# A two-layer graph kernel: TensorE's middle parts as loops, and another wait ahead of each adjacency transfer

## The chip, the cores and the metric

The kernel runs on all 8 cores of one Trainium2 chip. Every core computes 1,024 of the 8,192 output rows by itself; there is no exchange between cores. The metric is the device time of the slowest core in microseconds, and the time of a kernel is the median over several executions.

## The reference

What matters of the computation, with N = 8192 rows and 128 features:

```python
h = relu(layernorm(x))
a = (adj == 1)                                   # [N, N], int32 in memory
x = x + ((a @ h) / a.sum(axis=1)) @ W0.T + b0    # layer 0
h = relu(layernorm(x))                           # layer 1, attention
wh = h @ W1
e = leaky(wh @ a1 + (wh @ a2).T)                 # masked where adj <= 0
x = x + elu(softmax(e) @ wh)
```

Layer 1 of a core's 1,024 rows needs layer 0 of all 8,192 rows, so each core reads the whole adjacency matrix: 8192 x 8192 int32, 268 MB.

## The kernel before

**Tiling.** The adjacency matrix is read in 256 steps of 1 MB, a [128 x 2048] int32 tile each. 16 steps make a part of four 128-row tiles of layer 0. `parts` lists 13 whole parts (0 to 12, `WHOLE` = 13) and then smaller ones, of 2, 2, 2, 1, 1, 1, 1, 1, 1 tiles, so that little is left to do behind the last byte. Parts 2 and 3 (steps 32 to 63, `OWN_STEPS`) are the core's own rows, whose mask is packed into `bits` as well.

**One step g.** SyncE (SP) issues the DMA into slot g % 6 of `adj_in` (line 358). VectorE (DVE) compares the tile with 1.0 and writes `eq`, a ring of four fp16 tiles (line 700, `equal`). TensorE (PE) does 16 matmuls of eq against `h` into `agg_ps` (line 975, `aggregate`). In the own steps ScalarE (ACT) also reads the tile (line 429, `gate`).

**What lets a DMA go.** Before the DMA of step g, SP waits at line 353 (a call of `eq_wait`) for the comparison of step g - 6 while g < 40, and of step g - 4 from step 40 on (`IN_FLIGHT`); and for the gate of step g - 6 where that is an own step (line 355). A comparison in turn waits for its DMA and for the matmuls of step g - 4 (`eq_used`, ring of four).

**Work of a part that lies beside the steps.** At step 0 of part p ACT copies the four sums of part p - 1 out of PSUM (`take_sums`, line 440). After the comparison of step 1 DVE adds them to x and takes the layer-norm statistics (`residual`, lines 722 to 736), then the next comparisons, `shift_of_x1` and `logits` follow. POOL adds the bias b0 (line 385).

**Layer 1.** A unit n is one 128-column tile of the attention of all own rows: DVE makes a mask and a weight tile `prob` (`unpack`, `weights`, lines 816 and 828), PE does 8 fp32 matmuls, two passes each, into `strip_ps` (line 1012, `attend`). `units_at` puts six units in each of parts 4 to 9 (steps 6, 8, 10, 12, 14, 15), four in each of parts 10 to 12 (steps 6, 9, 12, 15), 16 behind them. `spread_u` (line 1000) spreads the row logits, at step 5 of parts 3 and 4.

Each engine's instructions are written out in full: all parts are unrolled in Python, on TensorE too. The order on each engine is fixed by this program, and semaphores that only count up tie the engines together.

Of the kernel before, what the change touches and what calls it, by code (L numbers as in the profile page):

```python
# [26 lines left out]
P = 128  # L27
# [3 lines left out]
OWN_FIRST = 2  # L31
# [17 lines left out]
def two_layer_gnn(nc, x, adj, rows, out):  # L49
# [21 lines left out]
    ADJ_RING, EQ_RING, GT_RING, PROB_RING, Y_RING = 6, 4, 2, 2, 4  # L71
    IN_FLIGHT = {0: ADJ_RING, 40: 4}
    X_BEFORE = {0: [2], 2: [3], 4: [4]}
# [39 lines left out]
    assert n == (WHOLE - 1) * TJ  # L113
    SINGLE = N - TJ
    for at in [(HALF, 5), (HALF, 6), (HALF, 7), (HALF + 1, 1), (HALF + 1, 5), (HALF + 1, 7),
               (HALF + 2, 5), (HALF + 2, 7), (HALF + 3, 3), (HALF + 4, 1),
               (HALF + 4, 3), (SINGLE, 3), (SINGLE + 1, 3), (SINGLE + 2, 3)]:
        units_at[at] = [n]
        n += 1
# [7 lines left out]
    CENTER_AT = (HALF + 2, 6)  # L127
    MIDDLE = OWN_TILES // 2

    ctx = ExitStack()  # L130
    with ctx:  # L131
        def sb(name, shape, dt):
            return ctx.enter_context(nc.sbuf_tensor(name, shape, dt))
# [47 lines left out]
        log_var = sb("log_var", [P, TJ], F32)  # L181
        cst = sb("cst", [P, 7], F32)
        w1_wide = sb("w1_wide", [P, D + 1], F32)
        h_sums = sb("h_sums", [P, JT], F32)
# [87 lines left out]
        h_made = sem("h_made")  # L272
        eq_made = sem("eq_made")
        eq_used = sem("eq_used")
        gt_made = sem("gt_made")
        pair_made = sem("pair_made")
        bits_made = sem("bits_made")
        agg_done = sem("agg_done")
        agg_taken = sem("agg_taken")
        xb_made = sem("xb_made")  # L280
        x1_made = sem("x1_made")
# [44 lines left out]

        def eq_wait(engine, g, piece=0):

            engine.wait_ge(eq_made, g + len([e for e, _ in LATE_PIECES if e < g]) + piece + 1)

# [3 lines left out]
        @block.sync  # L334
        def _(sp):
            def load_x(q):

                n, first = X_PARTS[q] * TJ, 2 + sum(X_PARTS[:q]) * TJ
                if q == 0:
                    n, first = 2 + n, 0  # L340
                sp.dma_start(head[:, first:first + n, :].rearrange("p t d -> p (t d)"),
                             x[first * D * P:(first + n) * D * P].rearrange("(p f) -> p f", p=P)
                             ).then_inc(x_loaded[q], 16)

            load_x(0)
            sp.dma_start(row_s[:], rows).then_inc(row_loaded, 16)
            load_x(1)
            for g in range(STEPS):
                for q in X_BEFORE.get(g, []):
                    load_x(q)  # L350
                limit = min(n for first, n in IN_FLIGHT.items() if g >= first)
                if g >= ADJ_RING:
                    eq_wait(sp, g - limit, len(cuts_of(g - limit)) - 2)
                    if own_steps_upto(g - ADJ_RING):
                        sp.wait_ge(gt_made, own_steps_upto(g - ADJ_RING))
                for i, (lo, hi) in enumerate(zip(cuts_of(g), cuts_of(g)[1:])):
                    loaded = adj_loaded[g % ADJ_RING] if i == 0 else piece_loaded[g, i]
                    sp.dma_start(adj_in[:, g % ADJ_RING, lo:hi], adj[g][:, lo:hi]).then_inc(loaded, 16)
            for b in range(STRIP_BANKS):
                lo, hi = strip_tiles(b)  # L360
                sp.wait_ge(out_made, b + 1)
                sp.dma_start(out[:, lo:hi, :], rest_own[:, lo:hi, :]).then_inc(out_stored, 16)
            sp.wait_ge(out_stored, 16 * STRIP_BANKS)
# [28 lines left out]
        def _(act):  # L392
# [39 lines left out]
            def take_sums(p):  # L432
                if p >= 1:
                    act.wait_ge(x1_made, 2 * p)
                for k in range(parts[p][1]):
                    if k < parts[p][1] - 1:
                        act.wait_ge(agg_done, sum(n - 1 for _, n, _ in parts[:p]) + k + 1)
                    else:
                        act.wait_ge(eq_used, step0[p + 1])
                    nc.scalar.activation(agg_raw[:, k, :], agg_ps[:, bank_of(p, k), 0:HW],  # L440
                                         ACT.Copy).then_inc(agg_taken, 1)

# [136 lines left out]
            for p in range(1, N):  # L579
                x1_at, norm_at, logit_at, u_at = phases(p)  # L580
                for s in range(parts[p][2]):
# [16 lines left out]
                    if s == LATE_PROJECT and parts[p - 1][0] >= LATE:  # L598
                        scale_rows(p - 1)
                    if s == u_at and p - 1 in OWN_BLOCKS:  # L600
                        row_factors(p - 1 - OWN_FIRST)
                    if (p, s) == TURN_AT:
# [13 lines left out]
        def _(dve):  # L616
# [74 lines left out]
            def equal(g, pieces=(0,)):  # L691
# [4 lines left out]
                for i in pieces:  # L696
                    part = slice(cuts_of(g)[i], cuts_of(g)[i + 1])
                    if i > 0:
                        dve.wait_ge(piece_loaded[g, i], 16)
                    nc.vector.tensor_scalar(eq[:, g % EQ_RING, part], adj_in[:, g % ADJ_RING, part], 1.0, None,  # L700
                                            ALU.is_equal).then_inc(eq_made, 1)

# [105 lines left out]
            def unpack(n):  # L808
# [5 lines left out]
                if n >= PROB_RING:  # L814
                    dve.wait_ge(prob_made, n - PROB_RING + 1)
                nc.vector.tensor_scalar(mask[:, slot].bitcast(I32), bits[:, :, e, :].bitcast(I32), TJ - 1 - k, 0x01010101,  # L816
# [117 lines left out]
        def _(pe):  # L934
# [17 lines left out]
            def aggregate(p, s):  # L952
# [12 lines left out]
                for i in range(tiles):  # L965
                    if s == 0 and first_tile + i >= TJ:
                        pe.wait_ge(agg_taken, tile_before(first_tile + i) + 1)
                    for k in range(columns):
# [33 lines left out]

            def attend(n, tiles=range(OWN_TILES)):
                pe.wait_ge(y_made, part_of_tile(n) + 1)
                if n < UNITS - 2:
                    pe.wait_ge(prob_made, n + 1)
                for i in tiles:
                    if n == UNITS - 2 and i % MIDDLE == 0:
                        pe.wait_ge(prob_made, n + i // MIDDLE + 1)
                    if n == UNITS - 1 and i % PER_BANK == 0:  # L1010
                        pe.wait_ge(prob_made, n + 1 + i // PER_BANK + 1)
                    mm = nc.tensor.matmul(strip_out(i), prob[:, n % PROB_RING, i * P:(i + 1) * P], y[:, y_of(n), :],  # L1012
                                          start=(n == 0 and i % PER_BANK == 0), stop=(n in (LATE - 1, UNITS - 1)),
# [3 lines left out]
                if i == OWN_TILES - 1:  # L1017
                    mm.then_inc(prob_used, 1)

            def turn_own(b):  # L1020
# [20 lines left out]
            def turn_late(k):  # L1041
# [5 lines left out]
                if k >= 1:  # L1047
                    pe.wait_ge(y_made, p)
                nc.tensor.transpose(late_turn, y[:, y_of(LATE + k), 0:D] if p < FINAL else final_normed[:], ident[:]).then_inc(late_turned, 1)
# [26 lines left out]
            spread_wa()  # L1076
            for p in range(1, N):
                for s in range(parts[p][2]):
                    aggregate(p, s)
                    if s == phases(p)[3] and p - 1 in OWN_BLOCKS:  # L1080
                        spread_u(p - 1 - OWN_FIRST)
                    if parts[p - 1][0] >= LATE and s == LATE_TURN:
# [61 lines left out]
```

## Time and profile before

| | |
|---|---|
| median of 3 runs | 842.27 us (837.41 to 844.35) |
| profiled execution, its own time | 838.54 us |
| its span, slowest core (core 5) | 836.8 us |
| spans of the eight cores | 827.8 to 836.8 us |
| PE busy | 654.7 us, 78% |
| DVE busy | 567.8 us, 68% |
| ACT busy | 209.1 us, 25% |
| DMA of the core | 274.17 MB, mean 328 GB/s |
| granted TensorE clock | 0.97 of full speed |

Times are microseconds on the slowest core. Busy shares are means over the whole span; "DMA share" of a stretch is the mean busy share of the core's 16 DMA engines. A row of a group of instructions gives its line, engine, output and input names, count, busy time, mean duration in ns, and the idle time of its engine just before it with what ended that.

### The profile page before, as it was taken

Reading aid. Unit: us, or ns where it says so; the run is one execution under the profiler, and the core shown is the slowest. Engines: PE = TensorE matmul, PEld = TensorE weight load, DVE = VectorE, ACT = ScalarE, POOL = GpSimd, SP = SyncE. Lnnn points to the kernel's source line nnn. Section 1 sums busy time; section 2 is a strip of 40 time slices with the busy share of each in tenths; the row PEclk is TensorE's granted clock in tenths of the full one; section 3 lists DMA queues with packets and bytes.
Section 4 is the critical chain, followed back from the end, with each engine's and each line's share of the span. In section 5 each row is a group of like instructions: output and inputs, shape, how many; then the busy total and the mean of one; then the engine's idle time right before and its main releaser. Section 6 shows DMA issues by size and latency. Waiting matters only on the chain. (4 is left out here: it accounts for less than half of the span.)

```text
span 836.8 us, 13614 instructions; the slowest of 8 cores (827.8 to 836.8 us)
## 1 busy us (share of the span) xinstructions
PE 654.7 (78%) x5440; PEld 545.7 (65%) x5440; DVE 567.8 (68%) x1133; ACT 209.1 (25%) x443; POOL 25.8 (3%) x31
## 2 busy tenths in 40 slices
PE   4897657657668887897988888877776879878896
PEld 3786545445457776675867767666665758657686
DVE  6875648576676867667676676757656577767767
ACT  5783107668520200102010010200102020112222
POOL 0001000000000000000000000000000000200000
PEclk9999998999999999999999989999999999999999
DMA  8999999999999999999999999999999999999992
GB/s 264 331 338 341 338 337 338 336 331 322 336 340 333 337 337 335 326 337 330 336 331 335 342 335 337 321 338 343 329 336 331 340 342 333 319 337 343 342 349 101
DMA packets 38513, 274.17 MB, mean 328 GB/s; under 512 B 4273, under 2 KB 4658, under 8 KB 5554
## 3 DMA queue, kind: packets, MB, share of 16 engines
q1 hardware_dynamic: 38450, 273.30, 97.1%
q8 instruction: 43, 0.70, 0.3%
q14 instruction: 20, 0.16, 0.1%
HBM read 272.76 MB, written 0.52 MB: 327 GB/s over the span
## 5 line engine op out<-in xcount | busy, mean ns | idle before, releaser
L975 PE MATMUL agg_ps<-h,eq 128*128 128x258 f16 x4032 | 508.2, 281 | 158.2 <-DVE eq L700 152.2
L975 PEld LDWEIGHTS agg_ps<-h,eq 128*128 128x128 f16 x4032 | 391.6, 100 | 261.6 <-DVE eq L700 187.9
L700 DVE TENSOR_SCALAR eq<-adj_in 128x2048 f16<-128x2048 int32 (+1 forms) x259 | 315.2, 1218 | 225.6 <-DMA adj_in<-in_adj 213.8
L1012 PE MATMUL strip_ps<-y,prob 128*128 128x129 f32 x1024 | 125.0, 275 | 2.1 <-DVE prob L828 1.6
L1012 PEld LDWEIGHTS strip_ps<-y,prob 128*128 128x128 f32 x1024 | 119.4, 192 | 3.4 <-issue 1.8
L440 ACT ACTIVATE agg_raw<-agg_ps 128x258 f32<-128x258 f32 x63 | 23.7, 387 | 366.5 <-PE agg_ps L975 365.1
L828 DVE SCALAR_TENSOR_TENSOR prob<-r_row,g_col,mask 128x1024 f32<-128x1024 f32 (+3 forms) x67 | 82.7, 1236 | 4.2 <-issue 1.2
L429 ACT ACTIVATE gt<-adj_in,cst 128x2048 uint8<-128x2048 int32 x32 | 63.3, 1998 | 47.7 <-DMA adj_in<-in_adj 47.6
L385 POOL TENSOR_TENSOR head<-head,a_and_b 128x512 f32<-128x512 f32 x16 | 20.1, 1261 | 689.3 <-DVE head L727 629.2
L727 DVE SCALAR_TENSOR_TENSOR head<-agg_raw,scale_deg,head 128x128 f32<-128x128 f32 x126 | 36.8, 347 | 1.5
L456 ACT ACTIVATE log_var<-mean_var,cst 128x4 f32<-128x4 f32 (+2 forms) x21 | 6.3, 299 | 121.1 <-DVE mean_var L736 121.1
L468 ACT ACTIVATE y<-head,shift,rstd 128x128 f32<-128x128 f32 x63 | 26.6, 486 | 16.3 <-DVE shift L640 16.2
L407 ACT ACTIVATE normed<-head,shift,rstd 128x128 f32<-128x128 f32 x64 | 26.3, 484 | 0.0
L816 DVE TENSOR_SCALAR mask<-bits 128x256 int32<-128x256 int32 x64 | 18.2, 286 | 2.3 <-ACT r_row L531 2.3
L742 DVE TENSOR_REDUCE h_sums<-h 128x4 f32<-128x1028 f16 x16 | 19.5, 1217 | 0.0
L489 ACT ACTIVATE y<-y 128x128 f32<-128x128 f32 x60 | 19.3, 388 | 0.0
L804 DVE CUSTOM_DVE_ANT_0 junk<-y,wa_row 128x128 f32<-128x128 f32 x63 | 15.0, 287 | 5.4 <-ACT y L468 5.4
L631 DVE BATCH_NORM_STATS2 stats<-head 128x6 f32<-128x128 f32 x64 | 13.1, 277 | 6.6 <-DMA head<-in_x 6.5
L708 DVE SCALAR_TENSOR_TENSOR gt<-gt 128x256 int32<-128x256 int32 x32 | 13.4, 420 | 3.5 <-ACT gt L429 3.5
L940 PE MATMUL strip_ps<-ident,normed 128*128 128x128 f32 x64 | 11.4, 307 | 5.5 <-ACT normed L407 5.5
L733 DVE BATCH_NORM_STATS2 stats<-head 128x6 f32<-128x128 f32 x63 | 14.3, 282 | 0.7
L940 PEld LDWEIGHTS strip_ps<-ident,normed 128*128 128x128 f32 x64 | 8.0, 155 | 8.3 <-ACT normed L407 8.3
(118 smaller groups left out, 214.6 us busy)
## 6 DMA issues: line engine op xcount, KB each, us to landing
adj_in<-in_adj SPq DMA_DIRECT2D x254, 1024.0 KB, 11.3
head<-in_x SPq DMA_DIRECT2D x3, 1024.0 KB, 18.4
adj_in<-in_adj SPq DMA_DIRECT2D x3, 512.0 KB, 8.6
head<-in_x SPq DMA_DIRECT2D x1, 640.0 KB, 5.8
head<-in_x SPq DMA_DIRECT2D x1, 512.0 KB, 7.5
adj_in<-in_adj SPq DMA_DIRECT2D x2, 256.0 KB, 7.8
out_rows<-adj_in SPq DMA_DIRECT2D x2, 192.0 KB, 1.9
out_rows<-adj_in SPq DMA_DIRECT2D x1, 128.0 KB, 1.9
```

The source lines that it names most:

```text
L385: nc.gpsimd.tensor_tensor(xs[:, e * TJ:(e + 1) * TJ, :], xs[:, e * TJ:(e + 1) * TJ, :], b_s.unsqueeze(1).broadcast_to([P, TJ, D]), ALU.add ...
L407: last = nc.scalar.activation(normed[:, c % 2, k, :], xs[:, j, :], ACT.Identity, bias=shift[:, j:j + 1], scale=rstd[:, j:j + 1])
L429: nc.scalar.activation(gt[:, n % GT_RING].rearrange("p k f -> p (k f)"), adj_in[:, g % ADJ_RING], ACT.Sign, bias=gate_bias).then_inc(gt_ma ...
L440: nc.scalar.activation(agg_raw[:, k, :], agg_ps[:, bank_of(p, k), 0:HW], ACT.Copy).then_inc(agg_taken, 1)
L468: last = nc.scalar.activation(y[:, y_of(j), 0:D], xs[:, j, :], ACT.Relu, bias=shift[:, j:j + 1], scale=rstd[:, j:j + 1])
L700: nc.vector.tensor_scalar(eq[:, g % EQ_RING, part], adj_in[:, g % ADJ_RING, part], 1.0, None, ALU.is_equal).then_inc(eq_made, 1)
L727: last = nc.vector.scalar_tensor_tensor(out=xs[:, j, :], in0=sums[:, k, low:low + D], scalar=scale_deg[:, k:k + 1], in1=xs[:, j, :], op0=A ...
L742: nc.vector.tensor_reduce(h_sums[:, js], h[:, js, HIGH:LOW + D], AX.X, ALU.add)
L828: nc.vector.scalar_tensor_tensor(out=prob[:, slot, own], in0=r_row[:, own], scalar=g_col[:, n:n + 1], in1=mask[:, slot].rearrange("p b f - ...
L940: mm = nc.tensor.transpose(turn_bank[c % 2][:, k * P:(k + 1) * P], normed[:, c % 2, k, :], ident[:])
L975: mm = nc.tensor.matmul(agg_ps[:, bank, 0:HW], rows, h[:, j, 0:HW], start=first, stop=last)
L1012: mm = nc.tensor.matmul(strip_out(i), prob[:, n % PROB_RING, i * P:(i + 1) * P], y[:, y_of(n), :], start=(n == 0 and i % PER_BANK == 0), s ...
```

## The change

**TensorE.** Parts 1 to 3 become a hardware loop of three rounds over one body, part 4 stands by itself, parts 5 to 9 are a loop of five rounds, parts 10 to 12 a loop of three. A body holds one part, written out. As a loop's wait must be against the same value in every round, the waits inside become credits: `take_one` waits for a semaphore to reach 1 and then takes 1 away with an instruction of its own. That holds for `eq_ready` (16 per part), `agg_free` (4), `prob_made` (one per unit), `y_made` (one per part). In the loops the row of `y` that a unit multiplies is computed in a register (`pe.snap`).

**The other engines** feed these credits. As `eq_ready` no longer counts up, each comparison of steps 16 to 249 is followed on DVE by a memset of one column (`tick`), which adds to `eq_made` for SP. ACT adds one small activation per part after the four copies of `take_sums`, for parts 0 to 11. `unpack(n)` now waits for the matmuls of unit n - 2 and not for its own earlier product. `spread_u(0)` and `row_factors(0)` move from step 5 of part 3 to step 1 of part 4.

**SyncE.** Each adjacency DMA from step 6 waits for the comparison of step g - 6, the one that frees its slot. From step 72 it waits as well for the landing of step g - 3. The limit of four from step 40 is gone.

```diff
--- before.py
+++ after.py
@@ -69,7 +69,6 @@
     ADJ_RING, EQ_RING, GT_RING, PROB_RING, Y_RING = 6, 4, 2, 2, 4
-    IN_FLIGHT = {0: ADJ_RING, 40: 4}
     X_BEFORE = {0: [2], 2: [3], 4: [4]}
...
@@ -112,6 +111,10 @@
     SINGLE = N - TJ
+
+    def units_in(p):
+        return [s for s in range(CHUNKS) if (p, s) in units_at]
+
     for at in [(HALF, 5), (HALF, 6), (HALF, 7), (HALF + 1, 1), (HALF + 1, 5), (HALF + 1, 7),
...
@@ -126,6 +129,16 @@
     MIDDLE = OWN_TILES // 2
+    SPREAD_AT = {(OWN_BLOCKS[-1] + 1, 1): 0, (OWN_BLOCKS[-1] + 1, 5): 1}
+    FAST = units_in(OWN_BLOCKS[-1] + 2)
+    SLOW = units_in(WHOLE - 1)
+    SLOW_FROM = next(p for p in range(WHOLE) if units_in(p) == SLOW)
+    assert all(units_in(p) == FAST for p in range(OWN_BLOCKS[-1] + 1, SLOW_FROM))
+    assert all(units_in(p) == SLOW for p in range(SLOW_FROM, WHOLE))
+    LOOPED = range(CHUNKS, WHOLE * CHUNKS)
+    UNITS_LOOPED = (WHOLE - 1) * TJ
+    LIMIT, LIMIT_FROM = 3, OWN_STEPS[-1] + 9
+    LAST_SLOT_WAIT = STEPS - 1 - ADJ_RING
 
...
@@ -180,6 +193,7 @@
+        tick = sb("tick", [P, STEPS + WHOLE], F32)
@@ -271,12 +285,14 @@
+        eq_ready = sem("eq_ready")
+        agg_free = sem("agg_free")
@@ -324,9 +340,19 @@
 
-        def eq_wait(engine, g, piece=0):
-
-            engine.wait_ge(eq_made, g + len([e for e, _ in LATE_PIECES if e < g]) + piece + 1)
+        def take_one(pe, credit):
+
+            pe.wait_ge(credit, 1)
+            pe.sem_inc(credit, -1)
+
+        def eq_wait(pe, g, piece=0):
+
+            if g < CHUNKS:
+                pe.wait_ge(eq_made, g + 1)
+            elif g in LOOPED:
+                take_one(pe, eq_ready)
+            else:
+                pe.wait_ge(eq_ready, g - LOOPED[-1] + len([e for e, _ in LATE_PIECES if e < g]) + piece)
 
...
@@ -348,9 +374,10 @@
                     load_x(q)
-                limit = min(n for first, n in IN_FLIGHT.items() if g >= first)
                 if g >= ADJ_RING:
-                    eq_wait(sp, g - limit, len(cuts_of(g - limit)) - 2)
+                    sp.wait_ge(eq_made, g - ADJ_RING + 1)
+                    if g >= LIMIT_FROM:
+                        adj_wait(sp, g - LIMIT)
                     if own_steps_upto(g - ADJ_RING):
...
@@ -437,8 +464,10 @@
                         act.wait_ge(eq_used, step0[p + 1])
-                    nc.scalar.activation(agg_raw[:, k, :], agg_ps[:, bank_of(p, k), 0:HW],
-                                         ACT.Copy).then_inc(agg_taken, 1)
+                    copied = nc.scalar.activation(agg_raw[:, k, :], agg_ps[:, bank_of(p, k), 0:HW], ACT.Copy)
+                    copied.then_inc(agg_free if p < WHOLE - 1 else agg_taken, 1)
+                if p < WHOLE - 1:
+                    nc.scalar.activation(tick[:, STEPS + p:STEPS + p + 1], eps, ACT.Copy).then_inc(agg_taken, TJ)
 
...
@@ -597,8 +626,8 @@
                         scale_rows(p - 1)
-                    if s == u_at and p - 1 in OWN_BLOCKS:
-                        row_factors(p - 1 - OWN_FIRST)
+                    if (p, s) in SPREAD_AT:
+                        row_factors(SPREAD_AT[p, s])
                     if (p, s) == TURN_AT:
...
@@ -698,7 +727,9 @@
                     nc.vector.tensor_scalar(eq[:, g % EQ_RING, part], adj_in[:, g % ADJ_RING, part], 1.0, None,
-                                            ALU.is_equal).then_inc(eq_made, 1)
+                                            ALU.is_equal).then_inc(eq_made if g < CHUNKS else eq_ready, 1)
+                if CHUNKS <= g <= LAST_SLOT_WAIT:
+                    nc.vector.memset(tick[:, g:g + 1], 0.0).then_inc(eq_made, 1)
 
...
@@ -812,7 +843,7 @@
                 if n >= PROB_RING:
-                    dve.wait_ge(prob_made, n - PROB_RING + 1)
+                    dve.wait_ge(prob_used, n - PROB_RING + 1)
                 nc.vector.tensor_scalar(mask[:, slot].bitcast(I32), bits[:, :, e, :].bitcast(I32), TJ - 1 - k, 0x01010101,
...
@@ -964,7 +995,10 @@
                     if s == 0 and first_tile + i >= TJ:
-                        pe.wait_ge(agg_taken, tile_before(first_tile + i) + 1)
+                        if p < WHOLE:
+                            take_one(pe, agg_free)
+                        else:
+                            pe.wait_ge(agg_taken, tile_before(first_tile + i) + 1)
                     for k in range(columns):
...
@@ -1000,22 +1034,45 @@
 
-            def attend(n, tiles=range(OWN_TILES)):
-                pe.wait_ge(y_made, part_of_tile(n) + 1)
-                if n < UNITS - 2:
-                    pe.wait_ge(prob_made, n + 1)
+            def attend(n, tiles=range(OWN_TILES), rows=None):
+
+                if n < UNITS_LOOPED:
+                    take_one(pe, prob_made)
+                else:
+                    pe.wait_ge(y_made, part_of_tile(n) + 1 - (WHOLE - 1))
+                if UNITS_LOOPED <= n < UNITS - 2:
+                    pe.wait_ge(prob_made, n + 1 - UNITS_LOOPED)
+                if rows is None:
+                    rows = y_of(n)
                 for i in tiles:
                     if n == UNITS - 2 and i % MIDDLE == 0:
-                        pe.wait_ge(prob_made, n + i // MIDDLE + 1)
+                        pe.wait_ge(prob_made, n - UNITS_LOOPED + i // MIDDLE + 1)
                     if n == UNITS - 1 and i % PER_BANK == 0:
-                        pe.wait_ge(prob_made, n + 1 + i // PER_BANK + 1)
-                    mm = nc.tensor.matmul(strip_out(i), prob[:, n % PROB_RING, i * P:(i + 1) * P], y[:, y_of(n), :],
+                        pe.wait_ge(prob_made, n - UNITS_LOOPED + 1 + i // PER_BANK + 1)
+                    mm = nc.tensor.matmul(strip_out(i), prob[:, n % PROB_RING, i * P:(i + 1) * P], y[:, rows, :],
                                           start=(n == 0 and i % PER_BANK == 0), stop=(n in (LATE - 1, UNITS - 1)),
...
                     mm.then_inc(prob_used, 1)
+
+            def whole_part(p, round=None):
+
+                unit = next((units_at[p, s][0] for s in units_in(p)), None)
+                y_at = (units_in(p) or [12])[1 if len(units_in(p)) == len(FAST) else 0]
+                for s in range(CHUNKS):
+                    aggregate(p, s)
+                    if (p, s) in SPREAD_AT:
+                        spread_u(SPREAD_AT[p, s])
+                    if s == y_at:
+                        take_one(pe, y_made)
+                    if s in units_in(p):
+                        if round is None:
+                            attend(unit)
+                        else:
+                            attend(unit, rows=pe.snap((round * len(units_in(p)) + unit) % (Y_RING * TJ)))
+                        unit += 1
 
...
@@ -1045,7 +1102,7 @@
                 if k >= 1:
-                    pe.wait_ge(y_made, p)
+                    pe.wait_ge(y_made, p - (WHOLE - 1))
                 nc.tensor.transpose(late_turn, y[:, y_of(LATE + k), 0:D] if p < FINAL else final_normed[:], ident[:]).then_inc(late_turned, 1)
...
@@ -1074,11 +1131,16 @@
             spread_wa()
-            for p in range(1, N):
+            with pe.Fori(0, OWN_BLOCKS[-1]):
+                whole_part(1)
+            whole_part(OWN_BLOCKS[-1] + 1)
+            with pe.Fori(0, SLOW_FROM - OWN_BLOCKS[-1] - 2) as round:
+                whole_part(OWN_BLOCKS[-1] + 2, round)
+            with pe.Fori(0, WHOLE - SLOW_FROM) as round:
+                whole_part(SLOW_FROM, round)
+            for p in range(WHOLE, N):
                 for s in range(parts[p][2]):
                     aggregate(p, s)
-                    if s == phases(p)[3] and p - 1 in OWN_BLOCKS:
-                        spread_u(p - 1 - OWN_FIRST)
                     if parts[p - 1][0] >= LATE and s == LATE_TURN:
...
```

## Rows read from the trace of the kernel before

**Rows 1.** The page: engines' busy us and instructions, DMA queues, adjacency issues.

```profile
PE 654.7 (78%) x5440; PEld 545.7 (65%) x5440; DVE 567.8 (68%) x1133; ACT 209.1 (25%) x443; POOL 25.8 (3%) x31
...
q1 hardware_dynamic: 38450, 273.30, 97.1%
q8 instruction: 43, 0.70, 0.3%
...
adj_in<-in_adj SPq DMA_DIRECT2D x254, 1024.0 KB, 11.3
```

**Rows 2.** Long stretches of core 5: width, engines' busy us, PEclk, DMA share, GB/s.

```profile
70.00:135.00 65.00, 42.03 (x319) 31.66 (x318) 35.05 (x76) 14.27 (x30) 2.52 (x2) 0.94 0.99 339
...
240.00:390.00 150.00, 126.47 (x1053) 107.26 (x1052) 105.81 (x172) 17.71 (x51) 3.78 (x3) 0.97 1.00 335
...
540.00:690.00 150.00, 115.80 (x960) 95.18 (x958) 95.38 (x165) 16.47 (x50) 3.78 (x3) 0.98 1.00 337
```

**Rows 3.** SP's waits (engine, line, releaser: us, times, longest); issues of L358, core 5.

```profile
SPq L358 <- DVE eq L700: 689.3, 248, 12.5
...
L358 SPq DMA_DIRECT2D adj_in<-in_adj x259: 327/328/782, 2.5 to 814.3; - x130
...
DMA to landing us min/median/max: 7.4/11.3/30.3
```

**Rows 4.** One DVE block, timeline of core 5: start, us, engine, what, idle before.

```profile
378.90 1.23 DVE L700 TENSOR_SCALAR eq<-adj_in 128x2048 f16<-128x2048 int32 x1 [0.23 <-DMA adj_in<-in_adj]
...
383.77 0.38 DVE L736 BATCH_NORM_AGGREGATE mean_var<-stats 128x2 f32<-128x6 f32 x4
384.06 1.19 DVE L700 TENSOR_SCALAR eq<-adj_in 128x2048 f16<-128x2048 int32 x1
...
396.85 1.23 DVE L700 TENSOR_SCALAR eq<-adj_in 128x2048 f16<-128x2048 int32 x1 [4.06 <-DMA adj_in<-in_adj]
```

**Rows 5.** Core 5 behind such blocks, three of nine parts, each with the stretch after.

```profile
234.10:246.00 11.90, 9.72 (x79) 7.57 (x80) 8.52 (x25) 4.46 (x12) 0.00 (x0) 1.00 1.00 326
...
385.20:399.30 14.10, 10.31 (x75) 7.94 (x76) 8.21 (x17) 3.31 (x10) 0.00 (x0) 0.88 0.98 318
...
637.40:649.20 11.80, 9.28 (x79) 7.40 (x80) 7.32 (x16) 3.32 (x10) 0.00 (x0) 1.00 0.97 320
...
246.00:272.00 26.00, 22.21 (x195) 19.35 (x193) 17.05 (x18) 0.27 (x1) 0.00 (x0) 1.00 1.00 335
...
399.30:423.70 24.40, 22.82 (x201) 19.90 (x199) 15.88 (x17) 0.00 (x0) 0.00 (x0) 1.00 1.00 337
...
649.20:674.30 25.10, 20.92 (x180) 17.52 (x177) 12.79 (x12) 0.00 (x0) 0.00 (x0) 1.00 1.01 341
```

**Rows 6.** Part 3, core 5, in stretches of 5 us.

```profile
185.00:190.00 5.00, 4.38 (x25) 2.99 (x22) 4.53 (x24) 4.13 (x9) 0.00 (x0) 0.66 0.93 290
190.00:195.00 5.00, 4.24 (x34) 3.27 (x34) 4.25 (x7) 5.00 (x7) 0.00 (x0) 1.00 0.98 311
195.00:200.00 5.00, 4.14 (x33) 3.04 (x32) 3.19 (x7) 4.59 (x5) 0.00 (x0) 1.00 1.00 321
```

**Rows 7.** PE's waits for the comparison in 301 to 551, then in 551 to 701.

```profile
PE agg_ps L975 <- DVE eq L700: 38.9, 32, 3.3
...
PE agg_ps L975 <- DVE eq L700: 32.5, 27, 3.2
```

**Rows 8.** Timeline of core 5: one step and one unit on PE.

```profile
407.24 1.96 PE L975 MATMUL agg_ps<-h,eq 128*128 128x258 f16 x16
...
411.36 1.95 PE L1012 MATMUL strip_ps<-y,prob 128*128 128x129 f32 x16
```

**Rows 9.** Groups by form: comparison; smallest DVE and ACT instructions.

```profile
L700 DVE TENSOR_SCALAR eq<-adj_in 128x2048 f16<-128x2048 int32 x254 | 312.4, 1230 | 225.6 <-DMA adj_in<-in_adj 213.8 <-PE agg_ps L975 10.6
...
L804 DVE DVE_READ_ACCUMULATOR2_ANT v_col<- 128x1 f32 x63 | 5.2, 82 | 0.0
...
L456 ACT ACTIVATE log_var<-mean_var,cst 128x1 f32<-128x1 f32 x5 | 1.5, 297 | 9.7 <-DVE mean_var L736 9.7
```

## The prediction

> **What bounds the kernel now.** I read the page first, for the share of each engine and of the DMA queues. The reader is to see that no engine is full: PE is busy for 78%, DVE for 68%, while the one queue of SP takes 97.1% of what 16 DMA engines have [rows 1]. Then the long stretches, where the share of the DMA engines is 0.99 to 1.00 and the rate 335 to 339 GB/s, whether SP lets six transfers go ahead (70 to 135 us, steps below 40) or four (the others) [rows 2]. A step of 1024 KB is 1.049 MB; at 336 GB/s it takes 3.12 us, and 256 of them 799 us of the 836.8. So the kernel runs at the pace of the adjacency stream, and a change can only win or lose by the rate of that stream, by gaps in it, or by what stands before the first and behind the last transfer. The last adjacency DMA is issued at 814.3 us [rows 3]; that part and the start are not touched.
>
> Then the waits of SP: 689.3 us in 248 waits for a comparison [rows 3]. That is pacing, not loss. A transfer lands 11.3 us after its issue [rows 1], 3.6 steps. So the usual issue of step g is 11.3 - 3 x 3.12 = 1.9 us ahead of the landing of step g - 3.
>
> Last the gaps. In each part DVE has a block, `residual`, between two comparisons: in [rows 4] from the end of the comparison at 378.90 until 384.06, so one comparison is late, and with a limit of four at the comparison the DMA four steps on is issued late. Some ten us later DVE waits 4.06 us for a landing. The stretch behind such a block runs at 326, 318 and 320 GB/s in three parts, the one after it at 335, 337 and 341 [rows 5]. Weighted, 321.1 against 337.6, or 4.9% of 12.6 us: 0.62 us a part. In part 3, where DVE and ACT have most to do, 15 us run at 290, 311 and 321 GB/s [rows 6], 1.35 us lost.
>
> **The change, part by part.**
>
> *The limit of four goes.* A late comparison no longer holds a DMA back, as the slot it needs was read six steps ago. Upper bound: all of the dips, 12 parts x 0.62 + 1.35 = 8.8 us. Lower bound: nothing, as the DMA share in these rows is 0.97 to 1.00 and the packets may be slow for another reason. I take only what the share itself shows as idle: 1.7% of 12.6 us, 0.21 us a part, 2.5 us in all, and 3% of 15 us in part 3, 0.45 us. Together -2.9 us.
>
> *The wait for the landing of step g - 3.* From step 72, 184 transfers are issued at that landing, 1.9 us later than now, with two in flight where there are three and a part. Then issue to landing must be three steps, 9.4 us. The shortest in the trace is 7.4 us [rows 3], so the stream can keep its pace with three. But the landing is that of the slowest of 16 engines, and the fastest may run dry before the new packets come. Lower bound 0. Upper bound: every step as slow as a stretch behind a block, 574 us x (337.6 / 321.1 - 1) = +29.5 us. Nearest are the same stretches by their share, and there few engines are idle; a dry engine also lets the slow one catch up, so the loss doesn't repeat in full. I take +1 us.
>
> *TensorE's code.* The page has 0.70 MB of instructions in 43 packets on queue 8, and PE has 2 x 5440 instructions [rows 1]: 64 bytes each, so these packets are PE's. 0.3% of 16 x 836.8 us over 43 is 0.93 us a packet on one engine. Written out, parts 1 to 12 are 12 x 512 + 48 units x 32 = 7,680 instructions; four bodies are 2,048 + 16 x 32 = 2,560. If what a loop repeats isn't fetched again, 5,120 instructions or 20 packets go: 19 us on one engine of 16, -1.2 us. If it is, nothing goes. I take -0.5 us.
>
> *TensorE's time.* 16 matmuls and 16 loads take 1.96 us, a unit's 32 instructions 1.95 us [rows 8]: 61 ns each. A body of parts 5 to 9 adds 27 credit instructions (16 + 4 + 1 + 6) and some 24 of register work: 51 x 61 ns = 3.1 us a part. PE waits 38.9 us for comparisons in five such parts, 7.8 us each, and 32.5 us in three of the later ones [rows 7]. Cover is left, so 0; without it the cost is the last rival's. A branch back may stop PE for a packet, 0.93 us, or for as long as a whole DMA takes to land, 11.3 us. Behind it stand the matmuls, then `eq_used`, then the comparisons; an issue is touched only when the matmuls are ten steps back, and they stand at about g - 4, so six steps, 18.7 us, are free once. Before it was four, 12.5 us. 0 again.
>
> A rule speaks against this loop. By the Trainium skill (Runtime: NRT & Kernel Launch, Instruction fetch mechanics) instructions are fetched ahead in sequence in 16 KB blocks, and a taken branch outside the present window has to wait for a fetch. The 43 packets for 0.70 MB agree with the block size; no row of this trace has a branch on PE. By it the sum would be without its -0.5 us and PE would stop at eight back edges, both inside what is covered above.
>
> *The other engines.* 234 memsets on DVE at the price of the smallest one there, 82 ns [rows 9], are 19 us beside 213.8 us in which the comparison waits for its DMA [rows 9]; each stands behind the comparison that PE waits for. In a block of `residual` they add 0.1 us, which the six slots cover. One small activation a part, 0.3 us [rows 9], holds up `residual`, which starts two comparisons later. `unpack` waits for a unit that PE finished about two steps earlier. `spread_u(0)` moves to part 4 step 1, ahead of the first use at step 6; what it feeds is not on the stream's path. The new SP wait has nothing queued behind it but later adjacency DMAs, and the output's, which come after all. 0 for all of these; without cover 19 us of DVE.
>
> **The sum.** -2.9 + 1 - 0.5 = -2.4 us against the execution's own time of 838.54 us (its span is 836.8): 836.1 us. The median of the runs shown is 842.27, 3.7 us above that execution, so the median to expect is 840 us, -0.3%.
>
> **The rivals.**
>
> *The dips were the limit's.* Then all 8.8 us come back, and the packets' 1.2 us: -10 us, 832 us. For it: the dips stand where a late issue would put them, in every part. Against: the DMA share hardly falls, and the six-deep stretch is at 339, no better than 335 to 337 by more than the rows scatter [rows 2].
>
> *Three in flight are too few* (slower). Place: SP's new wait. A step costs a third of issue to landing once that can't fall below 9.4 us; each 0.1 us above adds 184 x 0.033 = 6 us. If it settles at 9.6 to 9.7 us the time is 842 + 15 = 857 us; the bound above was +29.5. For it: the stretches behind a late issue are slower. Against: 7.4 us is possible [rows 3].
>
> *TensorE becomes the bound.* If a matmul whose operand comes from a register takes twice its 122 ns, 96 of them are 11.7 us a part; with 3.1 us and a packet at the back edge 15.7 us against a slack of 7.8. Over five parts 40 us behind, less the 18.7 us of cover: +21 us, 863 us. It decides from 11.5 us of added time a part. Against: nothing in this trace has such operands, for or against.
>
> *The stream doesn't care*, neither of depth nor of blocks: 842 us. This lies in my forecast's own range.
>
> **How the numbers follow.** Forecast with the last case, 835 to 847 us: 0.63. The dips' rival: 0.15. Three too few: 0.14. TensorE: 0.08. The predicted time is 840 us. Its range takes in the first rival whole and the lower half of the slower ones: 831 to 856 us. What this kernel's measurement can tell from no change is about 1%. Faster by over 1% (under 834 us) has the first rival, 0.15, and a little of the forecast: 0.16. Slower by over 1% (over 851 us) has most of the two slow rivals: 0.18. Within 1%: 0.66.
>
> **What would show it.** Each step in turn: issue to landing near 9.4 us from step 72, with SP's waits ended by landings; the stretches behind `residual` at the rate of their neighbours while the DMA share stays at 0.99 or more; queue 8 with about 23 packets if code is kept, about 43 or more if it is fetched again; PE's idle time at the back edges of a few us and still 30 us of waits for comparisons in parts 5 to 9. The prediction is wrong if the rate over 240 to 800 us moves by more than 1% from 335 GB/s, or if the comparison waits for `eq_used` in every step.

## The result and the profile after

The kernel after takes 835.93 us in the median of 22 runs (834.44 to 842.07), the kernel before 838.61 us in 22 runs beside it (837.25 to 844.35): a ratio of 0.9968, 95% interval 0.9955 to 0.9981. That is 0.3% faster, less than the 1% that the prediction called the smallest difference worth a name, but clear of the interval. The first three runs of the kernel before, with a median of 842.27 us, were on the high side; the prediction's 840 us was set 0.3% below those, and lies 0.5% above what the kernel after takes.

The page of the kernel after, its slowest core (core 0): span, engines, queues, the groups that the change touched, and the adjacency issues (name, KB, median us to landing).

```profile
span 835.0 us, 14175 instructions; the slowest of 8 cores (829.6 to 835.0 us)
PE 658.9 (79%) x5440; PEld 548.5 (66%) x5440; DVE 570.0 (68%) x1367; ACT 210.1 (25%) x455; POOL 25.8 (3%) x31
q1 hardware_dynamic: 38450, 273.30, 97.8%
q8 instruction: 23, 0.38, 0.2%
L1052 PE MATMUL strip_ps<-y,prob 128*128 (+1 forms) x1024 | 128.1, 278 | 4.4 <-issue 2.5
L732 DVE MEMSET tick<- 128x1 f32 x234 | 13.8, 59 | 0.0
adj_in<-in_adj SPq DMA_DIRECT2D x254, 1024.0 KB, 9.6
```

Against [rows 1]: queue 8 has 23 packets and not 43, so what a loop repeats isn't fetched again. Issue to landing is 9.6 us and not 11.3. The 234 new memsets cost 59 ns each, 13.8 us of DVE. PE runs the same 5440 matmuls.

What SP waits for now, and what PE waits for in the same two windows as in [rows 7], 301 to 551 and 551 to 701 us, on the slowest core. "PEq" is PE's sequencer, at line 346: the instruction that takes a credit.

```profile
SPq L382 <- DMA adj_in<-in_adj: 514.9, 184, 10.8
...
PE agg_ps L1009 <- PEq L346: 38.2, 39, 3.2
...
PE agg_ps L1009 <- PEq L346: 24.6, 22, 3.2
PE agg_ps L1009 <- DVE eq L729: 3.5, 2, 3.2
```

All 184 late transfers are released by a landing. PE's idle time in parts 5 to 9 is 38.2 us, where it was 38.9; the longest stop is 3.2 us. The loops took no slack from TensorE that it needed.

Now the stretches of the kernel after (width, busy us of PE, PEld, DVE, ACT, POOL, PEclk, DMA share, GB/s). First part 3, to be held against [rows 6]; then the 15 us around step 72, where six transfers in flight become three; then the rest.

```profile
185.00:190.00 5.00, 3.62 (x24) 2.52 (x22) 4.56 (x26) 4.13 (x10) 0.00 (x0) 0.78 1.02 328
190.00:195.00 5.00, 4.40 (x40) 3.55 (x38) 4.27 (x9) 5.00 (x3) 0.00 (x0) 1.00 1.01 341
195.00:200.00 5.00, 3.52 (x31) 2.64 (x30) 3.14 (x8) 4.42 (x3) 0.00 (x0) 1.00 1.01 333
...
235.00:250.00 15.00, 10.74 (x87) 8.38 (x85) 11.29 (x34) 3.36 (x9) 0.00 (x0) 1.00 0.91 286
...
390.00:540.00 150.00, 127.37 (x1057) 107.50 (x1055) 106.59 (x220) 16.33 (x51) 3.78 (x3) 0.97 1.00 335
540.00:690.00 150.00, 119.84 (x969) 98.66 (x967) 94.50 (x206) 16.23 (x50) 3.78 (x3) 0.95 1.00 336
```

Part 3's gap is gone: 328 to 341 GB/s where there were 290 to 321 (the slowest core of each execution, core 0 here and core 5 in [rows 6]). But at step 72 a new gap stands, 15 us at 286 GB/s with the DMA engines busy for 0.91: against 336 GB/s that is 2.2 us. Not every core has it; core 5 of the same execution runs there at 342, 342 and 328 GB/s. Behind it the rate is what it was, 335 to 336. So the stream as a whole is not faster on this core, nor in the mean of the eight (the table in group two), and the gain has to be looked for elsewhere. The experiments do that.

### The profile page after: what moved, and what is told of

Its sections match the earlier page's. It is cut to its first block and busy times, and to the rows that moved or that the text cites. A ratio compares the mean times of both kernels' runs of the same rounds, so it can differ in the third digit from the quotient of the medians.

```text
span 835.0 us, 14175 instructions; the slowest of 8 cores (829.6 to 835.0 us)
## 1 busy us (share of the span) xinstructions
PE 658.9 (79%) x5440; PEld 548.5 (66%) x5440; DVE 570.0 (68%) x1367; ACT 210.1 (25%) x455; POOL 25.8 (3%) x31
## 5 line engine op out<-in xcount | busy, mean ns | idle before, releaser
L1052 PE MATMUL strip_ps<-y,prob 128*128 (+1 forms) x1024 | 128.1, 278 | 4.4 <-issue 2.5
L732 DVE MEMSET tick<- 128x1 f32 x234 | 13.8, 59 | 0.0
```

## The experiments

There are three groups of four; each group shares its runs of the kernel before. The kernel after and the kernel with the loops alone stand in two of the measurements each. The first and the third group ran on chips on which the kernel before takes 850 us and scatters more, so their intervals are wider; only ratios are compared across groups. Spans of cores are from the lists of all runs, landings from the landing records of the trace, each for all eight cores.

### Group one: the halves of the change, and its size

**SyncE's waits alone**, in the kernel before:

```diff
-                limit = min(n for first, n in IN_FLIGHT.items() if g >= first)
...
-                    eq_wait(sp, g - limit, len(cuts_of(g - limit)) - 2)
+                    eq_wait(sp, g - ADJ_RING)
+                    if g >= 72:
+                        adj_wait(sp, g - 3)
```

> The kernel before with only SyncE's waits changed: slot from step 6, landing of step g - 3 from step 72; TensorE stays written out. Theory A (the sum of the prediction: the gaps behind the DVE blocks are given back, -2.9 us, and three in flight cost +1): ratio to before 0.998, the 5 us stretches of part 3 at 330 GB/s or more, 43 packets on queue 8. Theory B (the whole gain is TensorE's code, fewer instruction packets): ratio 1.000. Theory C (the limit of three keeps the 16 DMA engines together, and that alone earns it all): 0.997.

Measured: 0.9982 (0.9956 to 1.0008), 848.05 against 849.91 us, with 43 packets on queue 8. Part 3 runs at 333 to 352 GB/s in the three stretches, and 235 to 250 us show the new gap again, 289 GB/s at a share of 0.86. The ratio is theory A's, but its interval doesn't exclude B or C.

**The loops alone**, in the kernel after:

```diff
-    LAST_SLOT_WAIT = STEPS - 1 - ADJ_RING
+    LAST_SLOT_WAIT = STEPS - 1 - 4
...
-                    sp.wait_ge(eq_made, g - ADJ_RING + 1)
-                    if g >= LIMIT_FROM:
-                        adj_wait(sp, g - LIMIT)
+                    limit = ADJ_RING if g < 40 else 4
+                    sp.wait_ge(eq_made, g - limit + 1)
```

> The kernel after with the old limits at SyncE (comparison of step g - 6, from step 40 of step g - 4): the loops, credits and memsets alone. Theory A: ratio 0.9985 to 0.9995 (-0.5 to -1.2 us from 20 packets fewer), the dips behind the DVE blocks and in part 3 as before. Theory B: 0.997, all of the gain. Theory C: 1.000.

Measured: 0.9988 (0.9952 to 1.0023), 23 packets on queue 8. The same kernel ran once more in group three:

> The loops, credits and memsets with the old limits at SyncE once more, as 0.9988 with an interval to 1.0023 told nothing. 20 instruction packets of about 1 us on one DMA engine less: -1.2 us, ratio 0.9985. If the code is worth nothing: 1.000. If it is the larger part of the gain: 0.997.

Measured: 0.9978 (0.9952 to 1.0004). Weighted by their intervals the two give 0.998, with an interval of about 0.996 to 1.000: some 1.6 us for the code, more likely something than nothing, and not settled. With SyncE's 0.9982 the product is 0.996 to 0.997, as large as what the change measures; but each half's interval reaches 1.000, so neither half is shown by itself. In part 3 of this kernel the gap is there as before, with TensorE's loops in place, so it doesn't come from TensorE's written-out code. The second run, its slowest core (the first run's reads 300, 287 and 301 GB/s):

```profile
185.00:190.00 5.00, 2.94 (x18) 2.21 (x18) 4.52 (x17) 4.12 (x8) 0.83 (x1) 0.78 0.89 279
190.00:195.00 5.00, 3.63 (x27) 2.75 (x26) 4.93 (x25) 4.13 (x8) 0.00 (x0) 0.88 1.05 303
195.00:200.00 5.00, 4.40 (x39) 3.41 (x37) 4.27 (x11) 5.00 (x4) 0.00 (x0) 1.00 0.96 288
```

**Two in flight:** `LIMIT` 2 in place of 3.

> The kernel after with the wait from step 72 on the landing of step g - 2, so two in flight. A step costs half of issue to landing once that can't fall below 6.2 us. If it stays at the 7.6 us that is the shortest seen with three: 3.8 us a step, 184 steps x 0.68 = +125 us, ratio 1.15. If an emptier queue lets it fall to 6.2 us: ratio 1.00. The rival that three are already near too few says well over 1.10; theory A only that it is slower than three, by more than 2%.

Measured: 1.077 (1.072 to 1.082): slower by more than 2%, as theory A had it, and about half of the 1.15 that a step of 3.8 us would give. A transfer now lands 7.4 us after its issue in the median, 5.5 us at the least. Its page and a long stretch of its slowest core:

```profile
adj_in<-in_adj SPq DMA_DIRECT2D x254, 1024.0 KB, 7.4
...
390.00:540.00 150.00, 112.98 (x903) 93.74 (x901) 93.22 (x199) 16.32 (x51) 3.78 (x3) 0.94 0.96 292
```

Half of 7.4 is 3.7 us a step; the median is too long a measure, as 292 GB/s is 3.6 us. This is the price of a limit that is too tight: the share of the DMA engines falls to 0.96 and the rate by 12% (with SyncE's waits alone, on the same chip, it is 331 GB/s). With three the share is 1.00. The rival that three are near too few is refuted: from three to two the time rises by 8%, and from four to three by nothing of that kind (below).

**Three in flight from the start:** `LIMIT_FROM` 6 in place of 72.

> The kernel after with the landing wait from step 6 and not from step 72. In the kernel after, 235 to 250 us (the change from six in flight to three) run at 305, 282 and 272 GB/s. If that dip is a one-time cost of going from six to three, some 2 us are saved: ratio 0.994 to 0.995 to before, and no stretch of 5 us at 240 to 250 us under 320 GB/s. If the dip belongs to part 4's work on DVE, it stays and the ratio is 0.997. If six in flight is what saves part 3, the ratio is 0.999.

Measured: 1.0003 (0.9972 to 1.0033). The gap at 235 to 250 us is gone:

```profile
235.00:250.00 15.00, 9.90 (x77) 7.28 (x76) 11.33 (x42) 5.71 (x16) 1.26 (x1) 1.00 1.00 322
```

The slowest core of the kernel after has 286 GB/s there. Over all cores it is 306 to 335 GB/s here, 284 to 346 in the kernel after and 261 to 315 when that kernel ran again. The gap is thus the cost of going from six to three at once, and not of part 4. Yet the 2 us saved there don't show in the time. Of the three expectations the last fits the ratio, but not its reason: part 3 runs at 318 to 326 GB/s, no gap. The landings don't settle where it is lost: from step 6 to step 72 the mean of the cores is 209.9 us here, and 208.0, 209.1 and 210.8 us in the other three of this group, which keep six or four there. The mean core takes 843.8 us, 1.7 more than with SyncE's waits alone (842.1). Why an early limit of three loses what it saves at step 72 stays open; with intervals of 0.3% it may not lose it at all.

### Group two: how deep, and where

These four ran on a chip on which the kernel before takes 839.11 us.

**Six in flight to the end:** the landing wait left out.

```diff
-                    if g >= LIMIT_FROM:
-                        adj_wait(sp, g - LIMIT)
```

> The kernel after without any landing wait: SyncE waits for the slot alone, so up to six in flight to the end. Theory D (what earns is that a late comparison no longer holds a DMA back; the landing wait itself costs, as the rate beside equal DMA share is some 1% lower with three in flight: 331 to 333 GB/s against 337 to 340): faster than the kernel after, ratio to before 0.993 to 0.996. Theory C (the landing limit earns by keeping the DMA engines together): 1.000 or slower.

Measured: 0.9996 (0.9980 to 1.0012).

**Four:** `LIMIT` 4 in place of 3.

> The kernel after with the wait on the landing of step g - 4 in place of g - 3, from step 72. Theory D: between three and six in flight, ratio 0.994 to 0.997, and the dip at 235 to 250 us smaller than in the kernel after. Theory C: 0.998 or above.

Measured: 0.9966 (0.9951 to 0.9980), 835.24 us.

**The kernel after, unchanged:**

> The kernel after itself, beside the variants and on their chip: 0.997, as measured before, by every theory.

Measured: 0.9956 (0.9935 to 0.9976), 835.52 us.

**The kernel before with the old limit begun later:**

```diff
-    IN_FLIGHT = {0: ADJ_RING, 40: 4}
+    IN_FLIGHT = {0: ADJ_RING, 72: 4}
```

> The kernel before with one number changed: the limit of four at the comparison begins at step 72 and not at step 40. Neither loops nor landing wait. If part 3's gap is the whole of SyncE's gain: the 5 us stretches at 185 to 200 us at 330 GB/s or more, 1.4 to 2 us saved, ratio 0.998. If part 3 is slow for what DVE and ACT do there and not for the limit: 1.000 and the stretches as before.

Measured: 1.0008 (0.9983 to 1.0034). Its part 3 on the slowest core:

```profile
185.00:190.00 5.00, 3.96 (x21) 2.61 (x19) 4.54 (x24) 4.13 (x9) 0.00 (x0) 0.67 1.02 357
190.00:195.00 5.00, 4.68 (x36) 3.56 (x37) 4.25 (x8) 4.61 (x6) 0.00 (x0) 1.00 1.01 341
195.00:200.00 5.00, 3.71 (x32) 2.75 (x29) 3.19 (x6) 4.97 (x4) 0.00 (x0) 1.00 0.98 333
```

So the gap in part 3 is closed by one number, and that earns nothing that can be measured. Theory D fell as well: with six in flight to the end SP waits only for a comparison six steps back, and the kernel takes 837.8 us where three and four take 835.2 to 835.5. Where does it go? The landing records show a part of it. In the table each entry is a mean over the eight cores of the profiled execution, in us; landings of a step are the mean over its 16 DMA engines. The kernel before was profiled apart from the others, in an execution of 838.5 us.

| kernel | landing 40 to 72 | 72 to 160 | 160 to 250 | 250 to the last comparison |
|---|---|---|---|---|
| before | 101.4 | 274.5 | 280.2 | 18.9 |
| six in flight | 99.6 | 273.6 | 280.0 | 22.3 |
| four landed | 99.4 | 273.6 | 280.5 | 20.0 |
| after, again | 100.8 | 276.2 | 280.9 | 17.7 |

Six in flight win 2.9 us against the kernel before between the steps 40 and 250, as much as the prediction took for the limit's end. This kernel has the loops as well, though, and the profiled execution is one of each: 40 to 72 differs by 1.2 us between six in flight and the kernel after, whose waits are the same there. They lose 3.5 us behind step 250. What goes with it is the time between the first and the last of a transfer's 16 landings, one per DMA engine. On core 5, median of steps 160 to 253: 9.7 us with six in flight, 5.5 us with four landed, 3.8 us in the kernel before, 2.7 us with three. The slowest engine falls behind the others for as long as the depth lets it. In the middle nobody need wait for that, since a transfer that lands late was also issued early; this is argued from the table. At the last one it is waited for. The end of the stream on core 5, first with six in flight, then in the kernel after:

```profile
814.00:816.00 2.00, 2.00 (x21) 1.97 (x20) 1.78 (x4) 0.39 (x1) 0.00 (x0) 1.00 0.98 371
816.00:818.00 2.00, 1.98 (x33) 1.80 (x31) 1.90 (x5) 0.50 (x2) 0.00 (x0) 1.00 0.38 151
818.00:820.00 2.00, 1.79 (x31) 1.80 (x32) 2.00 (x8) 0.50 (x1) 0.00 (x0) 1.00 0.15 61
820.00:822.00 2.00, 2.00 (x37) 1.99 (x34) 0.88 (x3) 0.64 (x3) 0.00 (x0) 1.00 0.09 30
822.00:824.00 2.00, 1.99 (x32) 1.80 (x30) 1.84 (x4) 0.37 (x1) 0.00 (x0) 1.00 0.01 4
```

```profile
814.00:816.00 2.00, 1.39 (x24) 1.40 (x25) 1.69 (x6) 0.49 (x1) 0.00 (x0) 1.00 1.08 306
816.00:818.00 2.00, 2.00 (x37) 1.99 (x35) 1.37 (x5) 0.64 (x3) 0.00 (x0) 1.00 0.79 290
818.00:820.00 2.00, 1.99 (x32) 1.80 (x30) 2.00 (x5) 0.37 (x1) 0.00 (x0) 1.00 0.11 39
```

The reader is to see the last two columns, share and rate. With three in flight all engines finish nearly together. With six most are done by 817 us, and a few packets trickle on until 823: a share of 0.15 of 16 engines is two or three of them, 0.09 is one or two.

The table has a limit. Summed from landing 40 to the last comparison, four landed need 673.5 us, the kernel before 674.9, six in flight 675.6 and the kernel after, again, 675.6. The shorter tail of the kernel after only pays for its slower stream there, and nothing of the 2.3 us by which its median beats six in flight is seen; its profiled execution lies above its own average (mean core 833.1 us, against 831.7 over its runs). What the table shows is the tail. That the tail is what the times gain is not shown for the kernel after.

The second place is the metric. It takes the slowest of eight cores, and the lists of spans show how far they lie apart:

| kernel, group two | runs | mean core | slowest core | slowest less fastest |
|---|---|---|---|---|
| before | 30 | 833.6 | 837.7 | 9.2 |
| old limit from 72 | 12 | 833.5 | 838.2 | 9.7 |
| six in flight | 12 | 833.9 | 836.8 | 6.4 |
| four landed | 12 | 831.4 | 833.9 | 5.0 |
| after, again | 7 | 831.7 | 833.8 | 5.6 |

Of the 3.9 us that the slowest core gains in the kernel after, 1.9 us are gained by the mean core, and 2.0 us by the cores lying closer together. Both kernels with the limit at the comparison have the wide scatter; the three that are free of it have the narrow one. In groups one and three it is less marked: the loops alone, with the limit at the comparison, scatter by 10.6 and 12.4 us (before: 11.1 and 11.8), SyncE's waits alone by 9.8, three from the start by 9.5, the kernels of group three by 8.6 to 9.5. Only two in flight, with the engines' share at 0.96, scatter more, by 16.2. So inside each group the kernels with the limit at the comparison scatter more than the others, but for that one; how it drives the cores apart no run here shows.

### Group three: deep first, shallow last

If depth helps in the middle and hurts at the end, the limit should tighten late.

```diff
-                    if g >= LIMIT_FROM:
-                        adj_wait(sp, g - LIMIT)
+                    limit = max((first, n) for first, n in {0: 6, 216: 5, 228: 4, 240: 3}.items() if g >= first)[1]
+                    if limit < ADJ_RING:
+                        adj_wait(sp, g - limit)
```

This is the graded form. The others have the tables `{0: 6, 240: 3}` and `{0: 6, 72: 4, 240: 3}`.

> The kernel after without landing waits until step 240, from there on the landing of step g - 3. Theory E: the stream runs as with six in flight until 240 (72 to 160 in 273.6 us), then the change from six to three costs one dip of some 2 us, and the end is 18 us and not 22.3: ratio 0.996 to 0.998, clearly under the 0.9996 of six in flight to the end. If the lag at the last transfer isn't what six in flight loses by: 1.000.

> As three_at_end, but six in flight is cut back in steps: landing of g - 5 from step 216, of g - 4 from 228, of g - 3 from 240. Theory E: the same end, and the dip spread thin: ratio 0.993 to 0.996, as good as four_then_three. If the dip costs as much in three small steps as in one: as three_at_end.

> The kernel after with the landing wait on step g - 4 from step 72 and on g - 3 from step 240. Theory E (depth has two sides: with more in flight the stream is steadier, but the slowest DMA engine falls behind by as much as the depth allows, and at the last transfer that lag is paid once): between landing of step 250 and last comparison as short as in the kernel after (18 us, not 20), the rate from 72 to 240 as with four: ratio to before 0.993 to 0.995, the fastest so far. Theory C' (three all the way is what earns, by evening the cores): no better than the kernel after, 0.9956 to 0.997.

Measured, against 850.49 us: three at the end 0.9963 (0.9934 to 0.9992), graded 0.9957 (0.9924 to 0.9990), four then three 0.9956 (0.9925 to 0.9987). From landing 250 to the last comparison it is 17.5, 17.4 and 17.9 us, where six in flight to the end had 22.3. The expected tail came in all three: that depth at the end sets the tail is shown. Four then three was expected at 0.993 to 0.995 by theory E and at no better than 0.9956 by its rival, and measures 0.9956, which decides nothing. Three at the end has a ratio 0.0033 below that of six in flight to the end, though on another chip and with intervals that touch. One dip or three small ones: 287.8 us against 284.2 between landings 160 and 250 in one profiled execution each, which speaks for the graded form; the times don't tell them apart.

None of the three is shown to beat the kernel after, 0.9956 and 0.9968: it did not run beside them. The graded form has the lowest median of its group, 845.57 us, and that is all that can be said.

## Why the prediction was right, and where it was not

The number came out: -0.3% was forecast, -0.32% measured, and 835.93 us lies inside the range. That it fits so closely is in part luck. The sum behind it had the stream 2.4 us faster. In the profiled executions the stream from landing 40 to landing 250 takes 656.1 us before and 657.9 us in the kernel after run again (means of the cores): 1.8 us slower.

**What bounds the kernel.** Confirmed: the rate is 335 to 336 GB/s in the long stretches of both kernels, the DMA share 1.00.

**The limit of four goes, -2.9 us.** Borne out for the stream, in one execution each: 2.9 us less between the steps 40 and 250 with six in flight, part 3's gap closed. Wrong as a term of the time: with the loops and without a landing wait the kernel measures 0.9996, as the tail is 3.5 us longer. No run takes the limit away alone, with TensorE written out. The prediction set the tail down as untouched. That is the step that failed: it looked at when the last DMA is issued, 814.3 us before and 814.1 us after (slowest cores), and not at how far apart its 16 parts land.

**The wait for a landing, +1 us.** This step failed too, in its sign. With the landing wait the kernel is 2.3 to 2.5 us faster than without (835.5 and 835.2 against 837.8 us, one chip). It costs the gap at step 72 (72 to 160: 276.2 us against 273.6 with four or six, a mean of the cores of 2.6 us), and the tail is shorter by 4.6 us; in those executions the two kernels come out even, and the rest of the gain stays open. Its bounds were 0 and +29.5: the gain wasn't excluded for a reason, it was not thought of. Issue to landing near 9.4 us: 9.6 on the page, over all steps, and 9.3 on core 5 between 240 and 800 us. So the rival's 857 us for a page that says 9.6 was too simple a reading of the median.

**TensorE's code, -0.5 us.** The mechanism was right at its better end, 20 packets fewer; the size may be nearer to -1.6 us by the two runs of the loops alone, whose joint interval reaches none. By the rule of the Trainium skill (Runtime: NRT & Kernel Launch, Instruction fetch mechanics) a taken branch outside the window has to wait for a fetch. The trace doesn't agree for these loops, whose bodies have 512 to 704 matmuls and loads: 23 packets are what the program has written out once, and PE's longest stop for a comparison in parts 5 to 9 is 3.2 us, 3.3 before [rows 7].

**TensorE's time, 0.** Right. The matmul whose operand comes from a register takes 278 ns in the mean where it took 275. The rival that needed twice that had nothing in it.

**The other engines, 0.** Right as far as seen: a memset is 59 ns and not 82.

**What was left out.** The cores' scatter, 2.0 us of the 3.9 by which the slowest core is faster in group two. The prediction spoke of one core's stream throughout, while the metric is the slowest of eight. So the -0.3% was reached by a sum of which two terms were wrong and one missing.

**The rivals.** That all the dips were the limit's, 832 us: refuted by six in flight, 0.9996, where it wanted 0.988. Three too few: refuted by the kernel with two, which shows what too few looks like. TensorE as the bound: refuted, with 835.93 us and 38.2 us of waits left in parts 5 to 9. That the stream doesn't care for depth: nearly so in the middle, not at the end.

## What to carry to other kernels

In a kernel that one stream of transfers paces, a gap in the stream is not yet time: ask what the same depth does at the last transfer, where the lag of the slowest DMA engine shows in full (17.7, 20.0 and 22.3 us behind step 250 with three, four and six in flight). A limit that is looser in the middle than at the end gave the short tail, but no time that is shown to be better than three all the way. A limit on the landing beside the one on the slot did better than the slot alone, by 2.3 to 2.5 us; that it beats a limit on the consumer is likely here and not shown by itself. And where the metric is the slowest of several cores, look at the spans of all of them before and after: about half of this gain is in their scatter.

## What the runs showed of the hardware

The 16 DMA engines of a core don't keep step, and the depth of the queue sets how far they part: 2.7, 5.5 and 9.7 us between the first and the last landing with three, four and six transfers of 1 MB in flight (core 5, medians). The rate hardly depends on that (336 GB/s with three and with six, core 5, 240 to 800 us), but a cut from six to three at once costs some 2 us on the slowest core, with the engines' share down to 0.91. Two in flight lose 12% of the rate. TensorE's loops over 512 to 704 matmuls and loads ran without fetching their code again (23 packets where there were 43), and no stop of TensorE in parts 5 to 9 is longer than 3.2 us.
